# Issuing the row-maxima transfers of a four-layer attention kernel from SyncE instead of ScalarE

**Profile.** The page is one execution under the profiler, slowest core; times in us unless marked ns, Lnnn a source line. Parts: engine busy times, 40 slices in busy tenths (PEclk is TensorE's granted clock), DMA queues, the critical chain, the costliest instruction groups (busy, mean ns, idle before and its releaser), DMA issues.

```text
span 500.1 us, 8444 instructions
## 1 busy us (share of the span) xinstructions
PE 375.4 (75%) x3108; PEld 282.7 (57%) x3116; DVE 319.1 (64%) x644; ACT 232.6 (47%) x413; POOL 218.2 (44%) x180
## 2 busy tenths in 40 slices
PE   4628668486566766876985988979967996986956
PEld 2514346364444544654763755757755885765845
DVE  3424686997679789889698685677671743454231
ACT  2201857464334657737776677444613334422120
POOL 3996445266263476567555556134302311320000
PEclk9676998887777677597686776978995895969676
DMA  4694136207209108009042132251064010001010
GB/s 117 169 227 137 44 110 155 66 2 102 25 1 110 19 6 120 5 5 123 18 73 59 33 66 50 47 101 27 7 106 49 2 44 23 2 23 42 21 44 21
DMA packets 38513, 29.99 MB, mean 60 GB/s; under 512 B 4296, under 2 KB 37544, under 8 KB 38472
## 3 DMA queue, kind: packets, MB, share of 16 engines
q1 hardware_dynamic: 38104, 29.29, 29.7%
q10 hardware_dynamic: 368, 0.16, 0.2%
HBM read 10.58 MB, written 2.13 MB: 25 GB/s over the span
## 4 chain that ended last, share of the span: by engine, by line
PE 33%; issue 26%; DVE 16%; POOL 11%; ACT 5%; SPq 4%; DMA 4%; ACTq 0%; POOLq 0%; DVEq 0%
POOL prob_low L610 9%; PE m_ps L1072 7%; PE m_ps L1079 3%; DVE neg_max L881 3%; SPq L491 2%; ACT prob_high L711 2%; DMA k_st<-low 2%; PE t_ps L1134 2%; PE t_ps L1143 2%; PE m_ps L1202 2%; PE s_ps L1099 2%; PE o_ps L1176 2%; PE s_ps L1108 2%; PE m_ps L1231 2%; PE m_ps L1240 1%
## 5 line engine op out<-in xcount | busy, mean ns | idle before, releaser
L610 POOL TENSOR_TENSOR prob_low<-prob,prob_high 128x512 f16<-128x512 f32 x120 | 140.8, 1178 | 155.6 <-ACT prob_high L711 154.3
L711 ACT ACTIVATE prob<-t_ps,lift 128x512 f32<-128x512 f32 x128 | 88.5, 691 | 77.1 <-PE t_ps L1143 30.2
L711 ACT ACTIVATE prob_high<-t_ps,lift 128x512 f16<-128x512 f32 x128 | 88.3, 690 | 0.0
L881 DVE TENSOR_REDUCE neg_max<-s_ps 128x2 f32<-128x512 f32 x96 | 64.0, 684 | 22.6 <-PE s_ps L1099 22.2
L1099 PE MATMUL s_ps<-k_st,q_st 96*128 96x256 bf16 x192 | 43.7, 316 | 24.8 <-issue 12.0
L584 POOL TENSOR_TENSOR rstd<-var_eps,minus_half 128x2 f32<-128x2 f32 (+1 forms) x16 | 31.1, 1945 | 65.0 <-DVE var_eps L806 64.9
L1072 PE MATMUL m_ps<-xn,w_sb 128*128 128x256 f32 x192 | 55.6, 443 | 1.2 <-issue 1.0
L1134 PE MATMUL t_ps<-q_st,k_st 98*128 98x256 bf16 x192 | 44.3, 323 | 9.7 <-ACT prob_high L711 9.3
L1072 PEld LDWEIGHTS m_ps<-xn,w_sb 128*128 128x128 f32 x192 | 41.1, 224 | 8.7 <-issue 2.0
L877 DVE TENSOR_REDUCE neg_max<-s_ps 128x4 f32<-128x512 f32 x32 | 21.9, 688 | 37.4 <-PE s_ps L1108 37.4
L1168 PE MATMUL o_ps<-v_sb,prob_high 128*128 128x51 bf16 x384 | 36.4, 198 | 1.4 <-POOL prob_low L610 1.4
(11 more groups left out here) (123 smaller groups left out, 716.0 us busy)
## 6 DMA issues: line engine op xcount, KB each, us to landing
bias_kq<-bias_dram SPq DMA_DIRECT2D x6, 512.0 KB, 7.5
q_st<-high SPq DMA_DIRECT2D x24, 128.0 KB, 3.7
k_st<-high SPq DMA_DIRECT2D x24, 128.0 KB, 4.2
w_sb<-in_w SPq DMA_DIRECT2D x3, 768.0 KB, 5.2
q_st<-mid SPq DMA_DIRECT2D x16, 128.0 KB, 4.9
k_st<-mid SPq DMA_DIRECT2D x16, 128.0 KB, 5.8
x_in<-in_x SPq DMA_DIRECT2D x4, 256.0 KB, 4.2
bias_qk<-bias_dram SPq DMA_DIRECT2D x2, 512.0 KB, 4.7
```

Source lines behind the costliest of these rows:

```text
L610: pool.tensor_tensor(prob_low[(n - 1) % NPART][:], prob[(n - 1) % NPROB][:], prob_high[(n - 1) % NPART][:], ALU.subtract).then_inc(prob_sp ...
L711: ins = nc.scalar.activation(dst[:], t_ps[(n - 1) % 2][:, :], ACT.Exp, scale=SCALE, bias=lift[:])
L881: v.tensor_reduce(out=neg_max[u % 2][:, :, j], in_=s_ps[(n - 1) % 2][:, :].rearrange("p (q k) -> p q k", q=2), axis=AX.X, op=ALU.max, nega ...
```

**Old kernel.**

| | before |
|---|---|
| time, median of 3 runs | 501.98 us |
| span of the profiled execution | 500.1 us |
| mean granted TensorE clock (share of full speed) | 0.781 |
| busy: PE (TensorE matmul) / DVE (VectorE) | 375.4 us (75%) / 319.1 us (64%) |
| busy: ACT (ScalarE) / POOL (GpSimd) | 232.6 us (47%) / 218.2 us (44%) |
| chain that ended last, by share of the span | PE 33%, issue 26%, DVE 16%, POOL 11%, ACT 5%, SPq 4%, DMA 4%, ACTq 0% |
| longest landing of a transfer on that chain | DMA k_st<-low, 6.18 us from 123.21 us |
| TensorE's waits for `k_st<-low` landing | s_ps L1099: 3.9 us, 2 times; s_ps L1108: 3.1 us, 2 times |

**Computes.**

```python
x = x + _L0_conv_ref(_gn(x), ...)   # 8 heads of 16, 256x256 scores, relative bias
x = x + _L1_conv_ref(_gn(x), ...)   # 16 heads of 16, 256x256 scores, rotary embedding
x = x + _L2_conv_ref(_gn(x), ...)   # 16 heads of 16, chunks of the sequence
x = x + _L3_conv_ref(_gn(x), ...)   # attention along rows and along columns

# the core of layers 0 to 2, for every head
scores = jnp.einsum('bhqd,bhkd->bhqk', q, k) * SCALE
attn = jax.nn.softmax(scores, axis=-1)
o = jnp.einsum('bhqk,bhkd->bhqd', attn, v)
```

**Modification.** The wait for the copy into `max_t`, the wait for the stack to be free and the `dma_start` move from ScalarE's program into SyncE's, at the place that the item `maxrows` has in SyncE's own order. ScalarE keeps the copy, and its wait that an earlier transfer has emptied the tile. In SyncE's program the item `maxrows` of the first half of units 0, 1 and 2 also issues the loads of the later layers' weights (`later`); these now stand behind the new wait and transfer. The lags of SyncE's order (`LAGS["sync"]`) have no entry for `maxrows`; they have 0.075 for `split1` and 0.244 for `split2`.

```diff
@@ sync: for item in order_of("sync") @@
                         else:
                             stack(u, side, (1,), mid_done, n_split2[item])
                             stack(u, side, (2,), low_done, n_split2[item])
+                if kind == "maxrows":
+                    n, nh = n_maxrows[item], row_heads(u)
+                    sp.wait_ge(max_t_done, n)
+                    if u >= NSTACK:
+                        sp.wait_ge(shifted_ready, last_exp(u - NSTACK))
+                    sp.dma_start(q_st[u % NSTACK][KROWS:KROWS + MROWS, nh * item[2]:nh * (item[2] + 1), :],
+                                 max_t[(n - 1) % 2][0:MROWS * nh])\
+                      .then_inc(maxrows_loaded[(n - 1) % 2], 16)
                 if kind == "maxrows" and u < len(later) and item[2] == 0:
                     for dst, src in later[u][1]:
                         sp.dma_start(dst, src).then_inc(later[u][0], 16)
@@ scalar: if kind == "maxrows" @@
                     if n > 2:
                         act.wait_ge(maxrows_loaded[(n - 1) % 2], 16 * ((n - 1) // 2))
-                    nh, rows = row_heads(u), MROWS * row_heads(u)
+                    rows = MROWS * row_heads(u)
                     copy(max_t[(n - 1) % 2][0:rows], bank[0:rows, 0:P].bitcast(BF16)).then_inc(max_t_done, 1)
-                    act.wait_ge(max_t_done, n)
-                    if u >= NSTACK:
-                        act.wait_ge(shifted_ready, last_exp(u - NSTACK))
-                    act.dma_start(q_st[u % NSTACK][KROWS:KROWS + MROWS, nh * item[2]:nh * (item[2] + 1), :],
-                                  max_t[(n - 1) % 2][0:rows])\
-                       .then_inc(maxrows_loaded[(n - 1) % 2], 16)
```

**Forecast.** No single engine binds; the chain runs over TensorE, GpSimd and stack landings. 502 - 3 (ScalarE) + 3 + 2 (k_st<-low, units 4 and 5) + 1 (weights) = 505, partly made up: 504 us, range 497 to 512.

**Outcome.** The edit cost 4.1% of the run time.

The changed kernel is slower: the ratio to the kernel before is 1.041, with a 95% interval of 1.0335 to 1.0484, which is about 0.041 x 502 = 21 us. Its four runs took 522.2, 524.88, 533.0 and 535.35 us (median 528.94); the ratio leaves out the last two, in which the granted TensorE clock was 0.749 to 0.753 of full speed instead of 0.771 to 0.776.

A forecast was written before the change was run, and what follows sets the result against it.

The forecast's parts named there:

- Its mechanism: On SyncE, second row maxima precede the next unit's second split2, so k_st<-mid and k_st<-low must wait for them.
- In later units the maxima come before the splits, and each costs one issue: After units 4 and 5's key stacks, maxima precede the splits in SyncE's order; each costs one issue.
- the two places that were worked out: Key stacks of units 4 and 5: k_st<-low issued 3.9 and 4.3 us later, costing 3 and 2 us.
- the first sum there: Unit 4's k_st<-low issue moves from 123.21 to about 127.1 us, 3.9 us later; 3 us let through.
- The other six boundaries: Later units after units 4 and 5's key stacks: maxima come before the splits, each costing one issue.
- The way to a clear loss: About 4 us wait at seven unit boundaries of layers 1 and 2, half on path: 513 us; slower by over 1%: 0.35.
- Part of the delay made up in later units: Later units recover part of the delay, bringing the 505 us sum to 504 us.
- ScalarE's relief: 24 issues, 15 us, leave ScalarE's queue; a fifth, 3 us, shortens the span.
- The weights of layers 1 and 3 in front of the stacks: Weights wait for first maxima of units 0 and 2, standing before units 1 and 3's stacks: 1 us.

**Why the prediction was wrong.**

The prediction gave 504 us, with a range up to 512; the change cost about 21 us of 502 (ratio 1.041, interval 1.0335 to 1.0484). Its mechanism was the right one, its count of the places was not.

**The main cause.** The kernel works through 16 units, and TensorE can score a unit only when its key stack is filled; the last transfers into it are k_st<-mid and k_st<-low, issued by SyncE. SyncE issues in its program's order and waits before it issues. In that order the second row maxima of units 3 to 10 stand ahead of the next unit's k_st<-mid and k_st<-low, and ScalarE copies these maxima late, just before the next unit's scores. So at seven of these eight boundaries, those into units 4 to 10, k_st<-mid and k_st<-low now went out right behind the copy, k_st<-low about 2 us after its end; it landed some 4 us later, and TensorE stood still. Its waits for k_st<-low at the seven rose from 4.0 to 28.0 us, in the whole kernel from 7.0 to 32.2 us. With nothing but the wait for the copy put into SyncE's program at the eight places, and all transfers left on ScalarE, the kernel took 1.0453 times the time of before (1.0315 to 1.0591), about the loss of the whole change. With the change kept and these eight items alone moved behind the key stack, it took 0.9986 times (0.9932 to 1.004).

At the eighth boundary, into unit 11, the copy had ended at 391.98 us, before SyncE issued q_st<-low at 392.82, so the wait held nothing. TensorE's wait grew there from 2.94 to 4.22 us, and it was no shorter with the item moved behind the stack (4.34 us), or with 24 more transfers on SyncE and no wait for a copy (4.75 us); so the order is not what makes it longer.

The Trainium skill says in "DMA: Bandwidth & Descriptors", section "Anatomy of one DMA — SWDGE (gpsimd) path", that DMA engines do not wait on semaphores and that any such wait happens on the issuing sequencer before dispatch. The trace agrees for SyncE's transfers: at the boundary of unit 5 the four issues that stood behind one wait went out from 168.79 on (the maxima), at 169.55 (k_st<-mid, two) and 170.79 us (k_st<-low), right after the copy ended at 168.76, though only the first of them needed it.

**The step that failed.** The prediction held that the wait delays k_st<-low at two boundaries only, those of units 4 and 5, and that "In later units the maxima come before the splits, and each costs one issue"; its sum has no term for those units, and it shows no row of them. The trace of before says otherwise. In its timelines of SyncE and of ScalarE around the boundary of unit 6:

```profile
194.58 1.19 SPq L516 DMA_DIRECT2D k_st<-mid  x2
195.82 0.61 SPq L516 DMA_DIRECT2D k_st<-low  x1
```

```profile
200.01 0.37 ACT L617 ACTIVATE max_t<-m_ps 16x256 bf16<-16x256 bf16 x1 [1.50 <-PE m_ps L1118]
...
255.20 0.37 ACT L617 ACTIVATE max_t<-m_ps 16x256 bf16<-16x256 bf16 x1 [0.35 <-PE m_ps L1118]
```

The second maxima of unit 5 were copied at 200.01, 5.4 us after k_st<-mid of unit 6 had gone out at 194.58. It was so at seven of the eight boundaries (at units 7 and 8 by 5.4 and 6.4 us). It is the first half's maxima that come early: the copy at 255.20 is the first half of unit 7 and lies ahead of unit 8's k_st<-mid at 263.63, but the second half is copied only at 270.03. In place of one issue at each later boundary, the wait held k_st<-low back at five of the six, and TensorE's waits there grew by 18.2 us.

**Point by point.**

- That SyncE's order puts the second maxima ahead of the item that sends k_st<-mid and k_st<-low, and that this moves k_st<-low behind the copy: right, and the sizes at the two places that were worked out were near (the first sum there, 124.87 + 0.37 + 0.6 + 1.2, is 127.0 and not 127.1). At the boundary of unit 4 TensorE's wait grew by 4.80 - 2.42 = 2.4 us (3 us forecast), at that of unit 5 by 4.84 - 1.43 = 3.4 us (2 us forecast). At unit 4 the second maxima are not the only reason, and there the near size is in part luck: with their item moved behind the stack, TensorE still waited 4.76 us.
- The other six boundaries, forecast at one issue each: their waits rose from 0.15 + 2.94 = 3.1 us to 4.26 + 4.25 + 5.10 + 3.33 + 1.40 + 4.22 = 22.6 us. This is the term that was missing. All of it but the 1.3 us at unit 11 comes where the wait held k_st<-low back.
- The way to a clear loss that the prediction named was this mechanism at seven boundaries with half of 4 us on the path, 513 us. Seven were hit (into units 4 to 10), and TensorE's waits grew there by 24.0 us, 3.4 us at each, so it was mainly the size at each place that this had too small.
- Part of the delay made up in later units: little. Of the 25.2 us of added waits the span shows 22.9, of which 2.8 us were there at the first copy already and are found in the kernels without the loss too; so about 20 us came through and 5 us were made up. From one boundary to the next the lag never got smaller.
- ScalarE's relief, forecast at 3 us of 15: not shown. With the order mended, all 24 issues off ScalarE and on SyncE, the ratio is 0.9986 (0.9932 to 1.004), between 3.4 us gained and 2.0 us lost. It is a net figure: 24 more transfers issued by SyncE, with ScalarE keeping its own, gave 0.68% more time (0.3 to 1.06%), which is not clear of the spread of single runs; a relief of the forecast size may lie behind it or not.
- The weights of layers 1 and 3 in front of the stacks, forecast at 1 us: with them still late and the eight items moved, the kernel is at the time of before, and with them at their old places and the eight waits alone it lost as much as with the change. So they are no part of the loss that can be seen; their own price was not taken alone.

**What to carry to other kernels.**

A transfer that moves to another engine brings its wait along, and everything behind that wait in the new engine's order waits too. For each place compare two times of the trace before: when the awaited item is done, and when the next transfers of the receiving queue went out; do it for every repetition, since here two were checked and seven were hit. Where the waiting transfer has slack, place it behind those that have none: the same 24 transfers on the same queue then cost nothing that could be measured.

**What the runs showed that was not expected.**

An early issue is not always an early landing. At the boundary of unit 4, the chain of the changed kernel had k_st<-low issued at 129.57 and landed 4.50 us later, at 134.07. In the kernel with the eight items moved, its chain says (start, us, what):

```profile
126.13 8.14 DMA k_st<-low
```

Issued 3.4 us earlier, it landed at 134.27, no earlier, and TensorE waited 4.76 us there, as long as in the changed kernel. In both kernels the wait for unit 3's first maxima stands ahead of unit 4's first stack transfers, so the twelve transfers came close together. In the kernel with the eight items moved, the core's DMA engines were busy at least 93% in every microsecond from 121 to 132 us, and at 3% or less from 133 on: k_st<-low landed once they had worked off what stood ahead of it. So at this boundary the wait for the first maxima may be enough for the loss; it was not tried alone. At the boundary of unit 6 in the same kernel the earlier issue did help: k_st<-low went out at 200.33 and TensorE waited 0.43 us instead of 4.26.

On the chain of the changed kernel the landing took much the same at all six places, 4.03 to 4.50 us, while TensorE stood still for 1.40 to 5.10 us; the likely reason for the difference, not tried, is how much other work it had left there. At unit 11, which is not on that chain, its wait ended only 8.1 us after the issue (395.56 to 403.68).
